# Edge lists loaded in runs of 128 and turned on TensorE, two of five one-hot rows of a tile on GpSimd

### What is the reference?

```python
def _norm_weights(edge_index, n):
    src, dst = (edge_index[0], edge_index[1])
    mask = src != dst
    ones = jnp.where(mask, 1.0, 0.0)
    deg = jax.ops.segment_sum(ones, src, num_segments=n)
    dis = jnp.where(deg > 0, deg ** (-0.5), 0.0)
    w = jnp.where(mask, -dis[src] * dis[dst], 0.0)
    return (src, dst, w)
...
edge_index = jnp.stack([src, dst])
x = _layernorm(x + _L0_gnn_ref(x, edge_attr3_10x16, edge_index, ...))
x = _layernorm(x + _L1_gnn_ref(x, edge_weight, src, dst, ...))
x = _layernorm(x + _L2_gnn_ref(x, ..., src, dst))
x = _layernorm(x + _L3_gnn_ref(x, edge_index, ...))
```

### What does the change do?

The four lists are loaded as rows of 128 consecutive edges into a staging buffer (twelve transfers with a counter of their own), cast to f32, transposed by TensorE into PSUM and copied out to where they were before. The weights' counter is waited for behind the counting. Of the five one-hot rows of a tile the last two, `lane_t` and `lane_l`, are made by GpSimd with the same operation; TensorE waits for both engines.

```diff
                 sp.wait_ge(pads, 1)
-                for t, s, n in ((src_i, src, EDGES), (dst_i, dst, EDGES), (nxt_i, dst[1:EDGES], EDGES - 1),
-                                (ew_col, ew, EDGES)):
-                    load(t[:, 0:FULL], s[0:FULL * P].rearrange("(t p) -> p t", p=P))
-                    load(t[0:n - FULL * P, FULL:TILES], s[FULL * P:n].rearrange("(p t) -> p t", t=1))
+                for a, v, n in ((0, src, EDGES), (1, dst, EDGES), (2, dst[1:EDGES], EDGES - 1), (3, ew, EDGES)):
+                    v = v.bitcast(F32) if a < 3 else v
+                    for part, at, rows_, wide_ in ((0, 0, P, P), (1, P * P, FULL - P, P), (1, FULL * P, 1, n - FULL * P)):
+                        p0 = FULL - P if rows_ == 1 else 0
+                        sp.dma_start(staged[p0:p0 + rows_, a, part, 0:wide_],
+                                     v[at:at + rows_ * wide_].rearrange("(t p) -> t p", p=wide_)).then_inc(edges_in, 16)
...
+            pool.wait_ge(vstep, V_COLS)
+
+            def lanes_of_dst(g):
+                if g.c >= 2:
+                    pool.wait_ge(counted, g.lin(1, -1))
+                c = bass.ds(g.lin(1), 1)
+                _, lane_t, lane_l = hot_lane[g.b]
+                gp.tensor_scalar(lane_t, iota_lane, b_dst[:, c], v_tile[:, c], ALU.is_equal, ALU.mult)
+                gp.tensor_scalar(lane_l, iota_lane, b_dst[:, c], v_lane[:, c], ALU.is_equal, ALU.mult).then_inc(lanes_made, 1)
+
+            run_turns(TILES, 0, lanes_of_dst)
             leave(pool)
...
-            dve.wait_ge(loaded, 16 * LOADS)
-
-
-            v.tensor_copy(src_f, src_i)
-            v.tensor_copy(dst_col[:, :], dst_i)
-            v.tensor_copy(nxt_f, nxt_i)
+            dve.wait_ge(edges_in, 16 * EDGE_LOADS)
+            v.tensor_copy(staged_f[:, 0:3, :, :], staged[:, 0:3, :, :].bitcast(I32))
+            v.tensor_copy(staged_f[:, 3, :, :], staged[:, 3, :, :]).then_inc(as_float, 1)
+            dve.wait_ge(listed, 1)
+
+
+            v.tensor_copy(src_f, lists[0])
+            v.tensor_copy(src_i, lists[0])
+            v.tensor_copy(dst_col[:, :], lists[1])
+            v.tensor_copy(dst_i, lists[1])
+            v.tensor_copy(nxt_f, lists[2])
+            v.tensor_copy(ew_col[:, :], lists[3])
...
-                v.tensor_scalar(lane_s, iota_lane, b_src[:, c], mask[:, c], ALU.is_equal, ALU.mult)
-                v.tensor_scalar(lane_t, iota_lane, b_dst[:, c], v_tile[:, c], ALU.is_equal, ALU.mult)
-                v.tensor_scalar(lane_l, iota_lane, b_dst[:, c], v_lane[:, c], ALU.is_equal, ALU.mult)\
+                v.tensor_scalar(lane_s, iota_lane, b_src[:, c], mask[:, c], ALU.is_equal, ALU.mult)\
                     .then_inc(hots, 1)
 
             run_turns(TILES, 0, one_hot)
+            dve.wait_ge(loaded, 16 * LOADS)
...
-            pe.wait_ge(loaded, 16 * LOADS)
+            pe.wait_ge(as_float, 1)
+            for a in range(4):
+                t.transpose(lists[a][:, 0:P], staged_f[:, a, 0, :], ident[:, :])
+                i = t.transpose(lists[a][:, P:TILES], staged_f[0:TILES - P, a, 1, :], ident[0:TILES - P, 0:TILES - P])
+            i.then_inc(listed, 1)
...
                 pe.wait_ge(hots, g.lin(1, 1))
+                pe.wait_ge(lanes_made, g.lin(1, 1))
...
             t.drain().then_inc(tstep, 1)
+            pe.wait_ge(loaded, 16 * LOADS)
```

More of the change, by code:

```diff
@@ L261, in gnn_kernel @@
                              "alink", "dlink", "roots_in", "hots", "counted", "row_in"))
+        edges_in, as_float, listed, lanes_made = (sem(n) for n in ("edges_in", "as_float", "listed", "lanes_made"))
         seam = sem("seam")
@@ L298, in gnn_kernel @@
         spb, = (yTc[:, n, :] for n in range(1))
-        LOADS = 23
+        wide_rows = rows[:].rearrange("p a k d -> p (a k d)")
+        staged, staged_f = (wide_rows[:, n * 1024:(n + 1) * 1024].rearrange("p (a j d) -> p a j d", a=4, j=2) for n in range(2))
+        lists = [ps[:, 6 + a // 2, (a % 2) * TILES:(a % 2 + 1) * TILES] for a in range(4)]
+        LOADS, EDGE_LOADS = 15, 12
         V_COLS, V_WEIGHTS, V_BTC, V_TABLE = 1, 2, 3, 4
@@ L609, in link @@
                 dve.wait_ge(dlink, links[0])
-            for t in (src_i, dst_i, nxt_i):
-                v.memset(t, PAD)
-            v.memset(ew_col[:, :], 0.0)
+            v.memset(staged[:, 0:3, :, :].bitcast(I32), PAD)
+            v.memset(staged[:, 3, :, :], 0.0)
             v.memset(dst_row[:, 0:1], -1)
```

### What does the profiler show before the change?

How to read it: one execution, slowest core, us unless ns; L and a number is a source line. 1 busy time by engine, 2 the same in 40 slices (tenths; PEclk the granted TensorE clock), 3 DMA queues, 4 the chain that set the end, 5 groups by cost and what they waited for, 6 DMA issues and landing times. The chain is left out here.

```text
span 5009.4 us, 81294 instructions
## 1 busy us (share of the span) xinstructions
PE 3837.9 (77%) x22848; PEld 2952.3 (59%) x22848; DVE 3839.0 (77%) x16708; ACT 1980.8 (40%) x5548; POOL 3122.3 (62%) x3596
## 2 busy tenths in 40 slices
PE   2878788577699999999998777665459998983222
PEld 1334344466588888888886666554446666982222
DVE  3997877699888888888887999898654444876555
ACT  0004544355588888888887111111113322110000
POOL 0003333688688888888886544575774443767777
PEclk9996766699899999999999888898759999996555
DMA  8002222355422222222221333343445454772222
GB/s 118 1 19 71 82 82 76 103 195 192 158 73 77 77 75 76 77 77 77 77 77 60 101 96 95 101 141 120 157 137 168 165 169 155 247 220 76 73 74 67
DMA packets 392875, 536.83 MB, mean 107 GB/s; under 512 B 163788, under 2 KB 191353, under 8 KB 392172
## 3 DMA queue, kind: packets, MB, share of 16 engines
q1 hardware_dynamic: 320300, 404.19, 25.2%
q0 software_dynamic: 72128, 127.43, 9.3%
HBM read 275.12 MB, written 257.83 MB: 106 GB/s over the span
## 5 line engine op out<-in xcount | busy, mean ns | idle before, releaser
L1194 PE MATMUL ps<-u,rows 128*128 128x128 f32 x2744 | 579.3, 350 | 666.5 <-DMA rows<-lap,rows_of_lap 364.7
L1194 PEld LDWEIGHTS ps<-u,rows 128*128 128x128 f32 x2744 | 474.6, 246 | 791.7 <-DMA rows<-lap,rows_of_lap 361.2
L490 POOL DMA_INDIRECT rows<-state,rows_of_src x588 | 575.1, 978 | 415.5 <-issue 160.2
L753 DVE SCALAR_TENSOR_TENSOR x<-cont,x,ps 128x128 f32<-128x128 f16 x1372 | 469.6, 342 | 338.7 <-PE ps L1194 295.7
L490 POOL DMA_INDIRECT xin<-in_x_dram,dst_g x196 | 197.9, 1010 | 695.4 <-SPq L273 365.6
L490 POOL DMA_INDIRECT rows<-lap,rows_of_lap x392 | 393.2, 1003 | 311.8 <-PE ps L1194 175.6
L1024 ACT ACTIVATE sd<-mv,consts 128x4 f32<-128x4 f32 x588 | 174.9, 297 | 883.8 <-DVE mv L765 712.8
L530 POOL TENSOR_SCALAR x<-u,negm,rs 128x128 f32<-128x128 f32 x980 | 435.2, 454 | 100.4 <-DVE rs L897 98.0
L1019 ACT ACTIVATE yTa<-ps 128x512 f32<-128x512 f32 x392 | 234.3, 598 | 639.5 <-PE ps L1179 634.7
L555 POOL DMA_INDIRECT lk<-node_table,look_idx x392 | 385.3, 983 | 91.4 <-issue 80.0
L1333 PE MATMUL ps<-V,hT 128*128 128x128 f32 x3136 | 402.8, 282 | 5.5 <-ACT hT L1103 5.5
(11 more groups left out here) (228 smaller groups left out, 9818.7 us busy)
## 6 DMA issues: line engine op xcount, KB each, us to landing
state<-outb SPq DMA_DIRECT2D x196, 256.0 KB
state_h<-hb SPq DMA_DIRECT2D x98, 512.0 KB, 4.3
xin<-in_x_dram SPq DMA_DIRECT2D x196, 256.0 KB
out_dram<-outb SPq DMA_DIRECT2D x196, 256.0 KB
xin<-state SPq DMA_DIRECT2D x147, 256.0 KB
rows<-in_edge_attr_10x_dram SPq DMA_DIRECT2D x48, 320.0 KB, 3.2
state<-x3b SPq DMA_DIRECT2D x49, 256.0 KB, 2.2
state<-x SPq DMA_DIRECT2D x49, 256.0 KB
```

The costliest lines, as they stand in the source:

```text
L490: gp.indirect_dma_start(out=dest[:, at, k, 0:width], out_offset=None, in_=table_, in_offset=bass.IndirectOffsetOnAxis(ap=index[:, c:c + 1] ...
L753: v.scalar_tensor_tensor(t[0:np_, g.b, k, :], cont[0:np_, g.b, k, :], before, ps[0:np_, bk + g.b, k * P:(k + 1) * P], ALU.mult, ALU.add)\
L1194: i = t.matmul(bank(g.b)[:, k, :], rows[:, g.r, k, 0:P], sel[:, g.b, k, :], start=True, stop=True)
```

### How long did it take before?

| what | value |
|---|---|
| median of three runs | 5018.2 us |
| the profiled execution's own time | 5011.15 us |
| its span in the profile | 5009.4 us |
| busy: TensorE (PE) / VectorE (DVE) / ScalarE (ACT) / GpSimd (POOL) | 77% / 77% / 40% / 62% |
| 20 to 100 us: VectorE / TensorE / GpSimd busy | 23.11 / 14.30 / 0.00 us |
| 160 to 220 us: VectorE / TensorE / GpSimd busy | 60.00 / 52.31 / 0.00 us |
| granted TensorE clock, 0 to 300 us | 1.00 |

### What was expected?

The first stage was taken as bound by VectorE's wait for the lists, then by VectorE pacing 196 tiles. 5018 - 54 (loading) - 10 (tiles) gave about 4955 us, 4895 to 5045 us eight times in ten.

### Did it help?

Slower: a run takes 0.52% more time than it did.

| | before | after |
|---|---|---|
| median of the timed runs | 5019.22 us (8 runs, 5013.75 to 5029.21) | 5048.57 us (8 runs, 5038.89 to 5051.39) |
| ratio after / before | | 1.0052, 95% interval 1.0041 to 1.0063: slower |
| profiled execution's own time / its span | 5011.15 / 5009.4 us | 5041.24 / 5039.4 us |
| first one-hot row begins | 82.44 us | 22.84 us |
| a tile of the counting | 1.35 us | 1.785 us |

The counting starts 59.6 us sooner, and the first pass, which follows the first stage, begins 25 us later. The rest of the execution, from the first gather to the end, is 4640 us before and 4645 us after; a difference of 5 us lies within the spread of the kernel before. So the loss is made in the counting.

What follows compares the result with a forecast made beforehand.

Steps and rivals of the forecast that it cites:

- a counting of 1.3 us a tile: First stage's 196 tiles: 1.3 us each instead of 1.35, 255 us in all, a gain of only 10 us.
- Loading: Start of the first stage: lists loaded by 512-byte rows put the first one-hot row at about 28 us, 54 us earlier.
- GpSimd's two rows at "0.96 us a tile": Counting tiles: GpSimd's two one-hot rows priced by its scaling of 128x128 tiles, four in 1.92 us.
- The hand-offs: Counting tiles: an addition to GpSimd's 0.96 us a tile, given no size.
- Blocking between GpSimd and VectorE: Counting tiles: SBUF accesses block each other in part, so 1.3 us a tile instead of about 1.1 if free.
- The rival that the prediction named: Counting: GpSimd and VectorE fully take turns, 1.86 us a tile, 100 us more, about 5064 us; slower overall given 0.17.
- TensorE: Counting tiles: its share, 1.18 us before, should take 1.05 to 1.2 us when fed sooner.

### Why was the prediction wrong?

The forecast was 4955 us, faster: 54 us from the loading and 10 us from a counting of 1.3 us a tile instead of 1.35. Measured were 5048.57 us against 5019.22, slower. The loading was right; the price of GpSimd's rows was not, and it turned the sum round.

- **Loading: right, and slightly low.** Forecast: first one-hot row at 28 us, 54 us gained. Measured: 22.84 us instead of 82.44 us, 59.6 us gained. Its terms held: the lists were there at 11.72 us (forecast: ten-odd), cast, transposes and copies took 4.4 us until 16.16 us (a few), and the preparation took its 6.7 us; 28 us was only a generous sum of them. With the loading changed alone the kernel took 4959.08 us against 5013.61 us, a ratio of 0.9897 (0.9878 to 0.9916).
- **The step that failed: GpSimd's two rows at "0.96 us a tile", priced by four scalings of 128x128 in 1.92 us.** Same instruction, same shape, another operation: the scaling adds and multiplies, the one-hot row compares and multiplies. In a run with extra rows on GpSimd, and with every other compute engine idle, six add-and-multiply rows took 2.62 us, 0.44 each, and six compare-and-multiply rows 4.70 us, 0.78 each; f16 or f32 made no difference. So two rows cost 1.56 us a tile by themselves, more than the 1.35 us in which VectorE had made all five. By this price alone, as an estimate, the counting would have lost 196 x (1.56 - 1.35) = 41 us even with no contention at all. The hand-offs that the forecast added to the 0.96 us were nothing: GpSimd's rows follow each other without a gap.
- **Blocking between GpSimd and VectorE: foreseen, and it is the second half.** The forecast let the two block each other in part. A tile of the kernel after is 1.785 us, 0.225 us over the 1.56: 196 x 0.225 = 44 us. In the run with extra rows the same compare took 0.78 us with the other engines idle and 6.72 / 6 = 1.12 us with VectorE busy without a pause and TensorE at work. In the kernel after it goes with VectorE and not with TensorE: rows of 0.88 and 0.89 us had VectorE busy for 0.57 and 0.58 us, and TensorE for 0.27 and 0.73 us. By what mechanism VectorE stretches them no run shows.
- **The main cause of the measured outcome.** GpSimd sets the pace of the counting: it is busy 100.00 of 100 us there, and its tile of 1.785 us replaces VectorE's 1.35 us. That is 196 x 0.435 = 85 us lost. With the two rows on GpSimd and the old loading the kernel took 5106.31 us against 5013.61 us, and the first pass began 83.8 us later. Against the 59 us of the loading this leaves 25 us, and the first pass begins at 394.52 us instead of 369.52. The medians differ by 29 us, and by the ratio of 1.0052 (1.0041 to 1.0063) the difference is 26 us, 21 to 32; so nothing beyond the 25 us is shown.
- **The rival that the prediction named: VectorE and GpSimd take turns strictly, 0.90 + 0.96 = 1.86 us a tile, 5064 us.** It came near the measured 1.785 us and 5048.57 us by luck: the price it used was too low, and the turns were too strict. Strict turns of VectorE's 0.90 us and GpSimd's measured 1.56 us would be 2.46 us a tile. What ran was GpSimd without a gap, stretched, with VectorE beside it.
- **TensorE** was not the limit, as the prediction had it: it works 1.16 us a tile and waits for GpSimd the rest, at a granted clock of 1.00, the higher of its two levels.

The Trainium skill, page "SBUF — State Buffer", section "Who interferes with whom", says that VectorE and GpSimd share a pair of SBUF ports, that `tensor_scalar` on VectorE can take that pair in its two-port modes, and that whichever of the two comes second then fully blocks for the whole instruction. The stretch from 0.78 to 1.12 us agrees in direction; a block for the whole of each instruction is not what the runs show, since GpSimd kept 70% of its rate beside a VectorE that never paused. Whether VectorE's rows here ran in a two-port mode, no run shows.

The Trainium skill, page "GPSIMD Engine Reference", section "Engine selection", calls one-input elementwise work on GpSimd roughly line-rate, in a row that names add, multiply and maximum. For the compare of this change it does not hold at 128 elements a partition: 0.78 us on GpSimd, while VectorE begins such rows 0.22 us apart. The runs have this one length, so they do not part a fixed cost of the instruction from a cost of each element.

### What carries over to other kernels?

Price work that moves to another engine by the same operation on that engine, not by the same instruction and shape; on GpSimd a compare took 0.78 us and an add 0.44 us here. If no row of the profile has it, a dozen such instructions in a stretch where that engine idles give the price, alone and beside its neighbour, in one run. And time the parts of a change apart: the loading alone was worth 1.0%, and bundled with the rows on GpSimd the kernel came out 0.5% slower.

### What was not expected of the hardware?

GpSimd's `tensor_scalar` on 128x128 took 0.78 us with a compare as its first operation and 0.44 us with an add, in f16 and in f32 alike.

GpSimd's compare row gets longer beside VectorE: 0.78 us with an idle one, 0.907 on average in the whole change (0.975 and 0.839 for its two lines; VectorE 62% busy), 1.12 with one that makes its five rows without a pause, and 1.226 where VectorE makes four of five. While two of the last ran, VectorE was busy for 2.29 of 2.43 us, so its busy share alone does not set the length. VectorE lost less: its three rows of a tile took 0.475, 0.433 and 0.365 us in the whole change, against 0.428, 0.421 and 0.308 us for the same rows before, in sum 10% more, where GpSimd's two rows took 16% more than by themselves; and beside the 1.226 us rows VectorE's 128-lane rows took 0.303 us, no longer than without GpSimd.
